# Moving a pair of turns, a subtraction, the slot maxima and GpSimd's split inside one pass of a layer's second attention

### What does this kernel compute?

```python
x = x + tanh(g_xattn[0]) * xattn0(layernorm(x), ctx)
x = x + tanh(g_ffn[0])   * moe0(layernorm(x))          # top 2 of 8 experts
x = x + tanh(g_xattn[1]) * xattn1(layernorm(x), ctx, attention_bias)
x = x + tanh(g_ffn[1])   * slots1(layernorm(x))        # 16 slots a sequence

def xattn1(query, key, value, bias):
    q, k, v = proj(query, Wq), proj(key, Wk), proj(value, Wv)   # 16 heads of 16
    scores = einsum('bhqd,bhkd->bhqk', q, k) / sqrt(16) + bias
    out = einsum('bhqk,bhkd->bqhd', softmax(scores), v)
    return out.reshape(B, SQ, 256) @ Wo.T

def slots1(x):          # its first part, per sequence, lies in the same pass
    o = slots + mha(slots, x, x)       # softmax over the 128 tokens for 16 heads x 16 slots
    ...                                # one expert per slot, then x attends to the slots
```

### What does the change do?

Only the order inside a pass of the second attention changes; every product and every vector instruction is still there, with the same operands, and in the first attention nothing moves. On TensorE the two turns of `att` go from ahead of the second score half to behind it (line 1001 to the place of line 1020). On VectorE the moments `bn_stats` of tile k-3 go ahead of the product that makes `att`; `aT_lo` goes from ahead of the second maximum to right behind it; and the two slot maxima and their negation, which followed the four short steps of the maximum's split into three parts, go between these steps. On GpSimd the split of `x_all` into `x1_hi` and `x1_lo` goes from behind the second reciprocal root to between the two roots.

```diff
--- before.py
+++ after.py
@@ -995,12 +995,6 @@
                         last.then_inc(x1_p.sem, 1)
                     if not A and valid(k + 1):
                         input_turned(k + 1)
-                    if not A and valid(k - 2):
-                        pe.wait_ge(out_v.sem, out_v.at(k - 2, "att"))
-                        for c in range(C):
-                            last = nc.tensor.transpose(ps[7][:, c * P:(c + 1) * P],
-                                                       att[:, c * HC:(c + 1) * HC, :].rearrange("p h d -> p (h d)"), cv["ident"])
-                        last.then_inc(o_p.sem, 1)
 
                     if not A and k == -1:
                         constant_products(2, 0)
@@ -1010,15 +1004,15 @@
                     if A and 0 <= k < 2:
                         pe.wait_ge(pre_a.sem, pre_a.at(k + 1, "xT"))
                         values(k + 1, 5)
-                    if not A and k == B:
-                        last_tiles(pe)
-                        break
-                    if A and valid(k - 2):
+                    if valid(k - 2):
                         pe.wait_ge(out_v.sem, out_v.at(k - 2, "att"))
                         for c in range(C):
                             last = nc.tensor.transpose(ps[7][:, c * P:(c + 1) * P],
                                                        att[:, c * HC:(c + 1) * HC, :].rearrange("p h d -> p (h d)"), cv["ident"])
                         last.then_inc(o_p.sem, 1)
+                    if not A and k == B:
+                        last_tiles(pe)
+                        break
                     if not A and valid(k - 4):
                         pe.wait_ge(x1_a.sem, x1_a.at(k - 4, "xT"))
                         for m in range(C):
@@ -1492,6 +1486,23 @@
                     dve.wait_ge(ld_x[i % 2], dma_at(i, i % 2))
                     nc.vector.bn_stats(stat[:, 0, :], x_all[:, i + 1]).then_inc(ln_v.sem, 1)
 
+                def attention_rest(i):
+                    dve.wait_ge(av_a.sem, av_a.at(i, "aT"))
+                    before(dve, o_p.sem, o_p.at(i - 1, "O"))
+                    nc.vector.tensor_tensor(aT_lo[:, :, :], ps[7][:, 0:D].rearrange("p (c t) -> p c t", c=C),
+                                            aT_hi[:, :, :], ALU.subtract).then_inc(aT_v.sem, 1)
+
+                def slot_maximum(i, c):
+                    if c == 0:
+                        dve.wait_ge(x1_p.sem, x1_p.at(i, "s"))
+                        before(dve, x2_v.sem, x2_v.at(i - 1, "pn"))
+                    nc.vector.tensor_scalar(sc[:, c, :], ps[4][:, c * P:(c + 1) * P], qac[:, c:c + 1], None,
+                                            ALU.add, ALU.max, accum_out=smx[:, c:c + 1]).then_inc(x1_v.sem, 1)
+
+                def slot_negated(i):
+                    dve.wait_ge(x1_v.sem, x1_v.at(i, "s1"))
+                    nc.vector.tensor_scalar(snx, smx, -1.0, None, ALU.mult).then_inc(x1_v.sem, 1)
+
                 def logits(i):
                     dve.wait_ge(out_v.sem, out_v.at(i, "t"))
                     nc.vector.scalar_tensor_tensor(out=lg, in0=lg_sum, scalar=rq[:, 1:2], in1=bg_sb[:, :],
@@ -1577,14 +1588,14 @@
                         nc.vector.reciprocal(rden, avT[:, :, 1, 0]).then_inc(out_v.sem, 1)
                     if A and valid(nxt):
                         next_moments(dve, nxt)
+                    if not A and valid(ln_i):
+                        dve.wait_ge(out_v.sem, out_v.at(ln_i, "x"))
+                        nc.vector.bn_stats(stat[:, 1, :], x_all[:, ln_i + 1]).then_inc(n4_v.sem, 1)
                     if valid(out_i):
                         dve.wait_ge(out_v.sem, out_v.at(out_i, "den"))
                         before(dve, o_p.sem, o_p.at(out_i - 1, "aT"))
                         nc.vector.tensor_tensor(att, avT[:, :, 0, :], rden[:, :, None].to_broadcast([P, H, DH]),
                                                 ALU.mult).then_inc(out_v.sem, 1)
-                    if not A and valid(ln_i):
-                        dve.wait_ge(out_v.sem, out_v.at(ln_i, "x"))
-                        nc.vector.bn_stats(stat[:, 1, :], x_all[:, ln_i + 1]).then_inc(n4_v.sem, 1)
                     if not A and valid(nxt):
                         dve.wait_ge(ld_y[nxt % 2], dma_at(nxt, nxt % 2, 2))
                         nc.vector.scalar_tensor_tensor(out=x_all[:, nxt + 1], in0=yg[:, nxt % 2, 0, :],
@@ -1624,43 +1635,39 @@
                         with nc.allow_low_precision(reason="each sum has a single whole number"):
                             nc.vector.tensor_reduce(slot_i[:, :, sl_i], ohp2, AX, ALU.add).then_inc(rk_v.sem, 1)
 
-                    if not A and valid(out_i):
-                        dve.wait_ge(av_a.sem, av_a.at(out_i, "aT"))
-                        before(dve, o_p.sem, o_p.at(out_i - 1, "O"))
-                        nc.vector.tensor_tensor(aT_lo[:, :, :], ps[7][:, 0:D].rearrange("p (c t) -> p c t", c=C),
-                                                aT_hi[:, :, :], ALU.subtract).then_inc(aT_v.sem, 1)
                     if not A and k == B:
+                        attention_rest(out_i)
                         last_tiles(dve)
                         break
                     if valid(cur):
                         dve.wait_ge(s_p.sem, s_p.at(k, "h1"))
                         nc.vector.tensor_reduce(mx[:, 2:4, :], psS.rearrange("p b (j t) -> p b j t", j=4), AX, ALU.max,
                                                 negate=True).then_inc(mx_v.sem, 1)
+                        if not A and valid(out_i):
+                            attention_rest(out_i)
                         dve.wait_ge(mx_v.sem, mx_v.at(k, "h1"))
                         before(dve, m_p.sem, m_p.at(k - 1, "mT"))
                         nc.vector.tensor_copy(m2[:, :, 0, :], mx).then_inc(mx_v.sem, 1)
                         if A and valid(rt_i):
                             logits(rt_i)
+                        if not A and valid(rt_i):
+                            slot_maximum(rt_i, 0)
                         dve.wait_ge(mx_v.sem, mx_v.at(k, "hi"))
                         nc.vector.tensor_tensor(mrest, mx, m2[:, :, 0, :], ALU.subtract).then_inc(mx_v.sem, 1)
                         if A and valid(rt_i):
                             best_values(rt_i)
+                        if not A and valid(rt_i):
+                            slot_maximum(rt_i, 1)
                         dve.wait_ge(mx_v.sem, mx_v.at(k, "rest"))
                         nc.vector.tensor_copy(m2[:, :, 1, :], mrest).then_inc(mx_v.sem, 1)
                         if A and valid(rt_i):
                             best_experts(rt_i)
+                        if not A and valid(rt_i):
+                            slot_negated(rt_i)
                         dve.wait_ge(mx_v.sem, mx_v.at(k, "mid"))
                         nc.vector.tensor_tensor(m2[:, :, 2, :], mrest, m2[:, :, 1, :], ALU.subtract).then_inc(mx_v.sem, 1)
                     if A and k == 0:
                         tables(dve)
-                    if not A and valid(rt_i):
-                        dve.wait_ge(x1_p.sem, x1_p.at(rt_i, "s"))
-                        before(dve, x2_v.sem, x2_v.at(sl_i, "pn"))
-                        for c in range(C):
-                            nc.vector.tensor_scalar(sc[:, c, :], ps[4][:, c * P:(c + 1) * P], qac[:, c:c + 1], None,
-                                                    ALU.add, ALU.max, accum_out=smx[:, c:c + 1]).then_inc(x1_v.sem, 1)
-                        dve.wait_ge(x1_v.sem, x1_v.at(rt_i, "s1"))
-                        nc.vector.tensor_scalar(snx, smx, -1.0, None, ALU.mult).then_inc(x1_v.sem, 1)
                     if valid(nxt):
                         dve.wait_ge(ln_g.sem, ln_g.at(nxt, "rstd"))
                         before(dve, pre_p.sem, pre_p.at(k, "xT"))
@@ -1839,6 +1846,13 @@
                         pool.wait_ge(n4_v.sem, n4_v.at(k - 3, "mean"))
                         before(pool, n4_v.sem, n4_v.at(k - 4, "xh"))
                         rsqrt(n4_g, 1, k - 3, "var", "rstd")
+                    if not A and k < B and valid(k - 4):
+                        pool.wait_ge(x1_a.sem, x1_a.at(k - 4, "xT"))
+                        before(pool, x1_p.sem, x1_p.at(k - 5, "V"))
+                        v = x_all[:, k - 4].rearrange("p (c t) -> p c t", c=C)
+                        nc.gpsimd.tensor_scalar(x1_hi[:, :, :], v, 1.0, 0.0, ALU.mult, ALU.add).then_inc(x1_g.sem, 1)
+                        pool.wait_ge(x1_g.sem, x1_g.at(k - 4, "hi"))
+                        nc.gpsimd.tensor_tensor(x1_lo[:, :, :], v, x1_hi[:, :, :], ALU.subtract).then_inc(x1_g.sem, 1)
                     if valid(k + 2):
                         pool.wait_ge(ln_v.sem, ln_v.at(k + 2, "mean"))
                         before(pool, ln_v.sem, ln_v.at(k + 1, "xh"))
@@ -1858,13 +1872,6 @@
                     if not A and k == B:
                         last_tiles(pool)
                         break
-                    if not A and valid(k - 4):
```

(6 more changed lines are left out.)

### What does the profiler show before the change?

How to read it: one execution, slowest core, us unless ns; L and a number is a source line. 1 busy time by engine, 2 the same in 40 slices (tenths; PEclk the granted TensorE clock), 3 DMA queues, 4 the chain that set the end, 5 groups by cost and what they waited for, 6 DMA issues and landing times.

```text
span 1293.6 us, 38189 instructions
## 1 busy us (share of the span) xinstructions
PE 1260.5 (97%) x14749; PEld 1129.8 (87%) x14749; DVE 880.7 (68%) x2366; ACT 797.2 (62%) x1741; POOL 748.7 (58%) x833
## 2 busy tenths in 40 slices
PE   9999999998999999999999998999999999999899
PEld 8898898886999999999999977889999998655487
DVE  5888888876665566556555037999999997422298
ACT  5676677663777777777775446666666665432454
POOL 2678888764777877778775044566666653100142
DMA  6775654643777667777676811632111112499922
GB/s 222 239 252 181 200 199 166 214 153 103 258 224 239 217 220 223 239 216 221 220 232 227 322 50 38 234 98 68 51 51 51 51 43 88 170 428 428 352 80 75
DMA packets 103891, 237.51 MB, mean 184 GB/s; under 512 B 8992, under 2 KB 86176, under 8 KB 91296
## 3 DMA queue, kind: packets, MB, share of 16 engines
q1 hardware_dynamic: 97568, 218.29, 49.4%
q0 software_dynamic: 6144, 16.79, 4.0%
HBM read 174.22 MB, written 60.82 MB: 182 GB/s over the span
## 4 chain that ended last, share of the span: by engine, by line
PE 89%; DVE 4%; DMA 3%; issue 1%; ACT 1%; POOL 1%; SPq 0%; DVEq 0%; PEldq 0%; POOLq 0%; ACTq 0%
PE ps L2173 14%; PE psT L2158 7%; PE ps L716 6%; PE psS L693 5%; PE ps L1101 5%; PE psT L702 4%; PE ps L1043 4%; PE ps L2158 3%; PE psS L2158 3%; PE ps L1026 2%; PE ps L1060 2%; PE ps L2697 2%; PE ps L966 2%; PE psT L708 2%; DMA arena<-wset_dram 2%; PE ps L2414 2%
## 5 line engine op out<-in xcount | busy, mean ns | idle before, releaser
L2126 POOL TENSOR_TENSOR wb_lo<-arena,wb_hi 128x2048 fp32r<-128x2048 f32 x64 | 297.8, 4655 | 91.6 <-ACT wb_hi L2249 91.6
L2173 PE MATMUL ps<-wb_hi,hT_hi 128*128 128x256 f32 x528 | 152.1, 288 | 0.3 <-DVE hT_lo L2304 0.3
L702 PE MATMUL psT<-arena 32*128 32x128 f32 x2048 | 148.5, 283 | 0.4 <-ACT arena L1278 0.4
L2173 PE MATMUL ps<-wb_hi,hT_lo 128*128 128x256 f32 x528 | 147.9, 280 | 0.0
L2173 PE MATMUL ps<-wb_lo,hT_hi 128*128 128x256 f32 x528 | 147.8, 280 | 0.0
L693 PE MATMUL psS<-arena 32*128 32x256 f32 x1024 | 138.2, 388 | 0.8 <-ACT arena L1357 0.4
L2249 ACT CAST wb_hi<-arena 128x1024 fp32r<-128x1024 f32 x128 | 130.7, 1045 | 7.3 <-DMA arena<-w_dram 6.9
L702 PEld LDWEIGHTS psT<-arena 32*128 32x128 f32 x2048 | 124.1, 186 | 1.1 <-issue 0.6
L1724 POOL TENSOR_TENSOR arena<-arena,eps_sb 128x1 f32<-128x1 f32 x94 | 23.5, 250 | 146.4 <-DVE arena L1595 106.5
L2314 DVE TENSOR_TENSOR arena<-ps,arena 128x512 f32<-128x512 f32 (+1 forms) x39 | 25.4, 651 | 119.6 <-PE ps L2173 79.2
L693 PEld LDWEIGHTS psS<-arena 32*128 32x128 f32 x1024 | 92.6, 186 | 11.6 <-issue 6.1
(11 more groups left out here) (528 smaller groups left out, 3857.3 us busy)
## 6 DMA issues: line engine op xcount, KB each, us to landing
arena<-wset_dram SPq DMA_DIRECT2D x24, 2048.0 KB, 15.5
xs_rows<-arena SPq DMA_DIRECT2D x33, 1024.0 KB, 5.8
arena<-w_dram SPq DMA_DIRECT2D x32, 1028.0 KB, 5.8
arena<-w_dram SPq DMA_DIRECT2D x32, 1024.0 KB, 5.9
arena<-w_dram SPq DMA_DIRECT2D x7, 2052.0 KB, 13.5
w_sb<-xs_rows SPq DMA_DIRECT2D x33, 256.0 KB, 2.7
xs_rows<-arena SPq DMA_DIRECT2D x33, 256.0 KB, 5.5
arena<-ctxT_dram SPq DMA_DIRECT2D x63, 128.0 KB, 3.2
```

What stands on the lines that cost most here:

```text
L702: nc.tensor.matmul(psT[:, b, j * P:(j + 1) * P], kbd_[p, (k - 1) % NK, c, par, :], qT[p, (k - 1) % 3, c, :], start=j == 0, stop=False, ski ...
L2126: nc.gpsimd.tensor_tensor(wb_lo[:, u % 2, part], wb_raw[:, u % 2, part], wb_hi[:, u % 2, part], ALU.subtract).then_inc(w_g.sem, 1)
L2173: last = nc.tensor.matmul(ps[5][:, t * D:(t + 1) * D], hp[:, f, t * P:(t + 1) * P], wp[:, f, :], start=f == 0 and t == 0 and n == 0, stop= ...
```

### How long did it take before?

| | |
|---|---|
| median of 3 runs | 1297.47 us (1296.81 to 1299.4) |
| the profiled execution | 1295.46 us, its span 1293.6 us |
| PE busy | 1260.5 us (97%) |
| VectorE (DVE) busy | 880.7 us (68%) |
| ScalarE (ACT) busy | 797.2 us (62%) |
| GpSimd (POOL) busy | 748.7 us (58%) |
| granted TensorE clock | 1.00 |

### What was predicted before the run?

The prediction took TensorE to bound the later passes, and VectorE's work the early ones once the wait is gone. Six early passes gave 3.0 us, the last 0.5, later ones nothing: 1297.5 becomes 1294.0 us, range 1290.5 to 1297.6.

### Did it help?

| | before | after |
|---|---|---|
| median | 1297.57 us (22 runs, 1295.34 to 1301.40) | 1295.46 us (22 runs, 1291.81 to 1300.11) |
| the profiled execution | 1295.46 us, span 1293.6 us | 1295.62 us, span 1293.8 us |
| PE / DVE / ACT / POOL busy | 1260.5 / 880.7 / 797.2 / 748.7 us | 1262.2 / 864.7 / 794.6 / 745.5 us |

A forecast was written before the change was run, and what follows sets the result against it.

The forecast's parts named there:

- faster by over 0.2%: Outcome class for the whole kernel's time, given chance 0.57, against 0.34 for within 0.2% and 0.09 for slower.
- The early passes shrink from 10.0 to 9.5 us, because TensorE no longer waits for the product that makes the finished rows: Second attention, passes with stashed keys and values: 9.5 instead of 10.0 us each, 3.0 us over six full passes.
- It can't all be won, VectorE's own work sets the pass: Early passes: of TensorE's 0.78 us wait not all is won, as VectorE, busy 9.68 of 10 us, leaves 0.32 us.
- The cast that GpSimd lengthens from 0.17 to 0.64 us gives 0.47 us a pass: Early passes, behind the second maximum: moving GpSimd's split and `aT_lo` ends the overlap with GpSimd's subtraction, saving VectorE 0.47 us.
- The twenty later passes keep their length: Later passes of the second attention: TensorE is busy without a break and no product goes away, so they give nothing.
- The last passes give 0.5 us more: Last passes of the second attention, without keys to make: perhaps 0.5 us gained beyond the early passes' 3.0 us.
- The rival: Slot maxima and `aT_lo` delay the second maximum's split, and TensorE, by about 0.9 us in six passes: about 1300 us.

The follow-up runs named there:

- a fourth kernel: The kernel before with only TensorE's turned rows moved behind the second score half and the low part behind the second maximum: 1296.70 us, ratio 0.9992.

### Why was the prediction right in its number, and where its steps failed?

The forecast was 1294.0 us, that is 3.5 us less, in a range of 1290.5 to 1297.6 us. Measured were 1295.46 us, a ratio of 0.9981 (0.9973 to 0.9988), 2.1 us less by the medians and 2.5 us by the ratio. By a hair this lies within 0.2% of before, and not in "faster by over 0.2%", which had the larger chance. The main cause of the gain is that in passes 5 to 9 of the second attention, whose keys and values were made ahead, a pass went from 10.07 to 9.57 us, as TensorE no longer waits for the product that makes the finished rows; two smaller gains (1.3 and 0.5 us) and one loss (2.4 us) nearly cancel.

- "The early passes shrink from 10.0 to 9.5 us, because TensorE no longer waits for the product that makes the finished rows": right in size. Five passes gave 0.49 us each, pass 4 0.25 and passes 1 to 3 together 0.12 us, 2.8 us in all where six times 0.5 was forecast. The waits for that product, 8.3 us over ten, are gone; shorter ones for the low part of the turned rows and for the first maximum of the scores took part of their place.
- "It can't all be won, VectorE's own work sets the pass": right for the kernel with only the turned rows and the low part moved, where VectorE was idle for 0.28 us of a pass and passes 5 to 9 took 9.76 us (this kernel took 0.9992 of before, 0.9981 to 1.0004). Wrong for the full change: there VectorE waited 0.45 us for the first score half. What sets the pass is TensorE's work plus the 0.16 us or more that it waits while VectorE takes the first maximum (1.23 us), with eight turns to cover it.
- "The cast that GpSimd lengthens from 0.17 to 0.64 us gives 0.47 us a pass": this step failed. The cast did get short (0.17 us), but with GpSimd's order put back in the changed kernel the passes stayed at 9.58 us and the kernel at 0.9972 (0.9954 to 0.9990) of before. The lengthened step, now the next one (0.45 us), fits into VectorE's wait. The forecast length came out because this term stood in for two that were not in the sum: most of what interleaving saves, and the cheaper place of the low part. With the low part and the cast behind the second maximum, and both slot maxima between the steps, VectorE came from the start of that maximum to the next layer norm product in 2.47 us (841.51 to 843.98), where with only the turned rows and the low part moved it took 3.32 us (844.54 to 847.86), 0.42 of it the overlap. That the total was right is luck.
- The two halves of the change are not worth the same. TensorE's turned rows and the low part alone gave 0.30 us a pass. VectorE's and GpSimd's parts alone made the passes longer, 10.18 us, and the kernel 1.0011 (1.0000 to 1.0022) of before: TensorE then waited 0.92 us for the finished rows instead of 0.78. There the moments stand ahead of the product, which can explain it; they were not moved alone.
- "The twenty later passes keep their length": wrong by a little that adds up. They took 10.60 instead of 10.66 us, 1.3 us over 21 passes. This goes with the turned rows and the low part: it was 10.60 with only these moved, 10.65 with only the other parts.
- "The last passes give 0.5 us more": pass 31 gave 0.47 us, but the end of the attention, to which the sum gave no term, gave back 2.4 us (13.62 to 16.03 us from the last turn of the maxima to the next stage). In the last pass the wait for the finished rows had stood ahead of the transposed scores, and these scores then covered the time in which ScalarE and VectorE made the parts. Now TensorE does the scores first, waits 0.40 us for an exponential, and then 1.01 us for the low part. The order alone costs 0.70 us. In the profile of the changed kernel the granted clock then falls to half (1.2 instead of 2.4 GHz) for 3.4 us, which costs 1.58 us more. With constant products in the two waits the profile had no such stretch, and with the last pass alone in the old order the kernel took 1293.04 us, 0.9966 (0.9954 to 0.9977) of before.
- The stretch is not in every execution, so part of the measured time is chance. Over the runs whose mean clock was 1.000, the changed kernel (9 of 34) is 3.9 us faster than before (32 of 55).
- The rival, in which about 0.9 us of work put into the maximum's split meets TensorE (about 1300 us), didn't come: the added steps filled gaps, and the cast had become 0.47 us shorter. From the start of the second maximum to that of the split's last step it took 2.39 us (841.51 to 843.90) for 2.34 us before (841.70 to 844.04), and TensorE's waits for that part fell from 2.4 us in four to 1.5 us in two.

So the number was near by luck in two places: a missed gain of 1.3 us and a missed loss of 2.4 us stood against each other, beside an early pass forecast well for partly the wrong reason.

### What carries over to other kernels?

When two engines wait for each other within one pass, relieving one of them can lengthen the pass (10.18 us for 10.07), relieving the other gave 9.76 and relieving both 9.57: find the loop that the waits form, and test each half by itself. An order that pays in the steady passes of a pipeline is to be looked at again in its last pass, where other work covers the waits; here one exception for that pass was worth 2.3 us in the trace, 0.7 of it by the order alone, and about as much as the whole change. And an instruction lengthened by another engine is worth its extra time only where its engine has no wait behind it that takes it up.

### What did the runs show of the hardware?

- TensorE's granted clock fell to half for 3.4 us after two waits of 0.40 and 1.01 us within 3 us, in three profiles. With constant products in both waits it stayed full in the one profile taken. In a fourth kernel with the same two waits it stayed full too, and in some profiles it also fell near 19, 28 or 297 us, where the programs are the same. One such stretch cost 1.2 to 1.6 us.
- GpSimd's subtraction over 256 columns lengthened a short VectorE step beside it: the cast to 0.64 us, or the step behind it to 0.59 or 0.45 us, each 0.17 us alone. A slot maximum beside it kept its 0.35 us. In the changed kernel's early passes another step of VectorE (line 1687) took 0.62 us instead of 0.41 beside a descriptor-making instruction of GpSimd; in the later passes, where that instruction had begun 0.79 us ahead of the step instead of 0.52, the step took 0.41 us.
- Eight products of 128 columns right behind the eight short bf16 products took 1.00 us to the start of the next (915.23 to 916.23), and 0.89 us (914.42 to 915.31) when two turns stood between; the turns took 0.06 us more there. That is the 0.06 us of a later pass:

```profile
915.23 1.16 PE L1026 MATMUL ps<-x_all,w_sb 128*128 128x128 f32 x8
916.23 0.38 PE L1033 MATMUL ps<-const,arena 128*128 128x128 f32 x2
```
```profile
914.14 0.44 PE L1010 MATMUL ps<-const,arena 128*128 128x128 f32 x2
914.42 1.06 PE L1020 MATMUL ps<-x_all,w_sb 128*128 128x128 f32 x8
915.31 0.38 PE L1027 MATMUL ps<-const,arena 128*128 128x128 f32 x2
```
